# The statistics and the normalisation of the next chunk, moved to other places in the vector engine's order

## The chip, the cores and the metric

The kernel runs on the 8 cores of one Trainium2 chip. Each core works on one of the 8 sequences of the batch, with the same program and the same weights; no core waits for another. The metric is the device time of the slowest core in microseconds (us). A core has TensorE (PE, matmuls and transposes), VectorE (DVE), ScalarE (ACT), GpSimd (POOL) and SyncE (SP, which issues most transfers). Each runs its own list of instructions in order, and they meet at semaphores.

## The reference

For one sequence x of 4096 rows by 1024 columns there are two layers, each `x = x + s * silu(g)`:

```
xn = layernorm(x)
# layer 0
k, v = xn @ Wk.T, xn @ Wv.T ; r = sigmoid(xn @ Wr.T) ; kv = k * v
wkv[t] = state + exp(time_first) * kv[t] ; state = decay * state + kv[t]
s = (r * wkv) @ Wo.T
g = (silu(xn @ w_gate.T / 127) * (xn @ w_up.T / 127)) @ w_down.T / 127     # hidden 3072
x = x + s * silu(g) ; xn = layernorm(x)
# layer 1
d = differences of neighbouring rows of xn, normed; softmax of 2 * cosine with 512 guidance rows
s = weighted mean over the 8 last of (0.6 * d + 0.4 * softmax @ guidance)
g = xn @ ternary(weight).T * scale
out = x + s * silu(g)
```

## The kernel before

The sequence goes through in 8 chunks (`c` = 0 to 7) of 512 rows, four tiles of 128 rows each. x of a chunk lies in one of two buffers, `xa` for even and `xb` for odd chunks (`xcur`; the other is `xnext`). A chunk is, in PE's order:

1. `ln_apply(xcur, 0, xn0T, rstd0)`: for each of the four tiles DVE writes the normalised tile to `xnt` (one buffer), PE transposes it in eight steps to `pt`, DVE copies `pt` to `xn0T`.
2. `kvr` three times: k, v and r by 64 matmuls each; ACT takes k out, DVE takes v, ACT takes r with tanh into `trs`.
3. On DVE: k * v, the recurrence as eight scans, sixteen operations for wkv, and one of 4096 columns into `trs`. Meanwhile PE goes on with `up`, whose results DVE also casts out of `pa` and `pb` (to `up_sb`, in `argB`), and then with `gate`, which ACT takes out with silu; twice each, for half of the hidden columns.
4. The output matmuls by `wo`, the down matmuls by `wd` with the first layer's sum into `xcur`, and for each tile a square on ACT and a sum on DVE (`ln_sq_tile`).
5. `ln_finish(32)` and `ln_apply(xcur, 32, xn1T, rstd1)` for the second layer, the row differences, and `tile_pipeline` over four tiles (the last tile of the chunk before, and three of this one). Each ends with silu on ACT, a product on POOL, a sum on DVE (`tg`, in `argA`) and the store of the output by SP.
6. The passage to the next chunk, on DVE: the copy of one column of `mwb4`; the four sums of the next chunk's x, with ACT's squares beside them; `ln_finish(0)`; and the carry copies, lines 1021 to 1024, of what the next chunk needs from this one: `deprev`, `xn1last`, `xn1Tprev`, `x1prev`. The last of them sets `carry_v[c]`.

`ln_finish(off)` (lines 464 to 490) waits for DVE's and ACT's counters as they stand, makes four small operations for the mean and four for the variance on DVE, then ln and exp on ACT for the reciprocal root. The next `ln_apply` waits for that exp.

The weights come from memory anew in each chunk, through two buffers of 3 MB, `ring0` and `ring1`, by loads that SP issues in the order of the code. At the head of chunk `c`, before the load of `wk_i`, SP's list has the load of x for chunk `c + 1` (lines 754 to 763). It waits for all stores so far and for `carry_v[c - 1]`, since its target is the buffer that chunk `c - 1` worked in. Chunk 7 has no such load. Chunk 0 also converts the weights and prepares the second layer's, and so is far longer than the others.

In the rows, all instructions carry line 53, that of the recorder. `argA` stands for `argA1` and `argA2`, `mwb` for `mwb4`. The passages of the text are named by the two chunks, as 2/3.

Of the kernel before, what the change touches and what calls it, by code (L numbers as in the profile page):

```python
# [10 lines left out]
AF = mybir.ActivationFunctionType  # L11
ALU = mybir.AluOpType
AX = mybir.AxisListType.X
# [46 lines left out]
def _r(t, pat, **kw):  # L60
    return t.rearrange(pat, **kw)
# [57 lines left out]
def build_fused(T=512):  # L119
    NT = T // 128  # L120
    NCH = S // T
# [40 lines left out]
    xn0T = sbt("xn0T", [128, DB, T], BF16)  # L162
# [28 lines left out]
    xnt = sbt("xnt", [128, D], BF16)  # L191
    stats = sbt("stats", [128, 64], F32)
    statL = sbt("statL", [128, 40], F32)
    mwb4 = sbt("mwb4", [128, 8], BF16)
# [37 lines left out]
    for s_ in ("mi", "x0", "x1s", "w0", "w1", "g0", "g1", "gc", "gl", "c0", "c1", "t", "v", "a", "st"):  # L232
        sem[s_] = es.enter_context(nc.semaphore(s_))
    sem_mi, sem_t, sem_v, sem_a, sem_st, sem_gc = (
        sem["mi"], sem["t"], sem["v"], sem["a"], sem["st"], sem["gc"])
    sem_x = [sem["x0"], sem["x1s"]]
# [5 lines left out]
    R = Rec()  # L242
    E = {k: R.eng(k) for k in ENGS}
# [3 lines left out]
    def psum_use(key):  # L247
        g = psum_guard.get(key)
        if g is not None:
            E["tensor"].wait(g[0], g[1])  # L250

    def psum_set(key, sm, count):
        psum_guard[key] = (sm, count)
# [3 lines left out]
    def buf_use(eng, name):  # L257
        g = buf_guard.get(name)
        if g is not None:
            E[eng].wait(g[0], g[1])  # L260

    def buf_set(name, sm, count):
        buf_guard[name] = (sm, count)
# [7 lines left out]
    for (dst, srcp) in [(identb[:], ident_d), (cvec[:], cvec_d),  # L271
# [15 lines left out]
                        _inc=(sem_x[0], 16))  # L287
    x_ld = {0: (0, R.bump("x0", 16))}
# [166 lines left out]
    def ln_sq_tile(xcur, j, off, sqslot):  # L455
        cs = off + 8 * j
        sqs_ = sq4[:, sqslot, :] if sqslot < NT else sq4[:, 2 + (sqslot - NT), :]
        E["scalar"].activation(sqs_, xcur[:, j, :], AF.Square,
                               accum_out=stats[:, cs + 1:cs + 2], _inc=(sem_a, 1))
        E["vector"].reduce_sum(stats[:, cs + 0:cs + 1], xcur[:, j, :], axis=AX,  # L460
                               _inc=(sem_v, 1))
        return R.bump("a"), R.bump("v")

    def ln_finish(off):
        E["vector"].wait(sem_v, R.val("v"))
        E["vector"].wait(sem_a, R.val("a"))
        for j in range(NT):
            cs = off + 8 * j
            kw = {} if j < NT - 1 else {"_inc": (sem_v, 1)}
            E["vector"].tensor_scalar(stats[:, cs + 2:cs + 3], stats[:, cs + 0:cs + 1],  # L470
                                      -1.0 / D, None, ALU.mult, **kw)
        v_mneg = R.bump("v")
        E["vector"].wait(sem_v, v_mneg)
        for j in range(NT):
            cs = off + 8 * j
            kw = {} if j < NT - 1 else {"_inc": (sem_v, 1)}
            E["vector"].scalar_tensor_tensor(stats[:, cs + 3:cs + 4],
                                             stats[:, cs + 0:cs + 1],
                                             stats[:, cs + 2:cs + 3],
                                             stats[:, cs + 1:cs + 2],  # L480
                                             ALU.mult, ALU.add, **kw)
        v_var = R.bump("v")
        E["scalar"].wait(sem_v, v_var)
        var_cols = _r(stats[:, off:off + 8 * NT], "p (j k) -> p j k", j=NT)[:, :, 3:4]
        E["scalar"].activation(var_cols, var_cols, AF.Ln, scale=1.0 / D,
                               bias=cvec[:, 0:1], _inc=(sem_a, 1))
        a_ln = R.bump("a")
        E["scalar"].wait(sem_a, a_ln)
        E["scalar"].activation(var_cols, var_cols, AF.Exp, scale=-0.5, _inc=(sem_a, 1))
        return R.bump("a")  # L490

    def ln_apply(xcur, off, xnT, a_rstd):
        E["vector"].wait(sem_a, a_rstd)
        xnT_done = None
        for j in range(NT):
            cs = off + 8 * j
            E["vector"].tensor_scalar(xnt[:], xcur[:, j, :], stats[:, cs + 2:cs + 3],
                                      stats[:, cs + 3:cs + 4], ALU.add, ALU.mult,
                                      _inc=(sem_v, 1))
            v_apply = R.bump("v")  # L500
            E["tensor"].wait(sem_v, v_apply)
            psum_use("pt")
            for i in range(DB):
                kw = {} if i < DB - 1 else {"_inc": (sem_t, 1)}
                E["tensor"].transpose(pt[:, i * 128:(i + 1) * 128],
                                      xnt[:, i * 128:(i + 1) * 128], identb[:], **kw)
            t_tp = R.bump("t")
            E["vector"].wait(sem_t, t_tp)
            E["vector"].tensor_copy(xnT[:, :, j * 128:(j + 1) * 128],
                                    _r(pt[:], "p (i t) -> p i t", i=DB),  # L510
                                    _inc=(sem_v, 1))
            xnT_done = R.bump("v")
            psum_set("pt", sem_v, xnT_done)
        return xnT_done
# [218 lines left out]
    def tile_pipeline(tiles, v_stats, v_rden):  # L733
        n = len(tiles)
        st = {0: tile_dots(0, tiles[0][0], v_stats)}
        ti = {0: tile_gw(0, st[0][0])}
        for idx in range(n):
            sl = pt_seq[0] % 2
            v_bw = tile_t2blend(idx, sl, ti[idx], st[idx][1])
            if idx + 1 < n:  # L740
                st[idx + 1] = tile_dots(idx + 1, tiles[idx + 1][0], v_stats)
            dcm, x1src, xnTsrc, mmat, use_prev, out_rows = tiles[idx]
            tile_numf1(idx, sl, dcm, x1src, xnTsrc, mmat, use_prev, out_rows,
                       v_rden, v_bw)
            if idx + 1 < n:
                ti[idx + 1] = tile_gw(idx + 1, st[idx + 1][0])
            pt_seq[0] += 1

    sq_fc = {}
    rstd0 = None  # L750
    for c in range(NCH):
        xcur = xa if c % 2 == 0 else xb
        xnext = xb if c % 2 == 0 else xa
        if c + 1 < NCH:
            E["sync"].wait(sem_st, R.val("st"))
            if c - 1 in carry_v:
# [5 lines left out]
                _inc=(sem_x[par], 16))  # L762
            x_ld[c + 1] = (par, R.bump("x%d" % par if par == 0 else "x1s", 16))

        if c == 0:
# [3 lines left out]
            for j in range(NT):  # L769
                ln_sq_tile(xcur, j, 0, j)  # L770
            rstd0 = ln_finish(0)
        xn0T_done = ln_apply(xcur, 0, xn0T, rstd0)
        E["tensor"].wait(sem_v, xn0T_done)

        def kvr(w_int, mode, dst):
            cv = None if c > 0 else w_int
# [63 lines left out]
                                         ALU.mult, _inc=(sem_v, 1))  # L840
        s0_done = R.bump("v")

        E["vector"].wait(sem_st, R.val("st"))
        for q in range(2):
            colr = slice(q * HID // 2, (q + 1) * HID // 2)
# [28 lines left out]
            for hb in range(HQ):  # L874
# [11 lines left out]
                elif q >= 1:  # L886
# [3 lines left out]
                                       _inc=(sem_a, 1))  # L890
# [4 lines left out]
                                       _inc=(sem_v, 1))  # L895
# [39 lines left out]
        for j in range(NT):  # L935
            key, reg = pregs[j % 3]
            psum_use(key)
            for hb in range(HB):
                wdv = wdv0 if hb < HQ else wdv1
                hbl = hb % HQ  # L940
                for h2 in range(2):
# [11 lines left out]
                                   _inc=(sem_a, 1))  # L953
# [11 lines left out]
                                             _inc=(sem_v, 1))  # L965
# [9 lines left out]
            emit_l1_prep()  # L975

        rstd1 = ln_finish(32)
        xn1T_done = ln_apply(xcur, 32, xn1T, rstd1)
        E["vector"].wait(sem_v, xn1T_done)
        if c > 0:  # L980
# [8 lines left out]
        tiles = []  # L989
# [9 lines left out]
        for idx, tl in enumerate(tiles):  # L999
# [1 line left out]
        v_stats = stats_batch(len(tiles))  # L1001
        v_rden = dens_batch(len(tiles), v_stats, c == 0)
        tile_pipeline(tiles, v_stats, v_rden)
        E["vector"].wait(sem_v, R.val("v"))
        E["vector"].tensor_copy(mwb4[:, 0:1], mwb4[:, len(tiles):len(tiles) + 1],
                                _inc=(sem_v, 1))
        R.bump("v")

        if c + 1 < NCH:
            xnx = xb if c % 2 == 0 else xa  # L1010
            E["scalar"].wait(sem_x[x_ld[c + 1][0]], x_ld[c + 1][1])
            E["vector"].wait(sem_x[x_ld[c + 1][0]], x_ld[c + 1][1])
            for j in range(NT):
                if j >= 2:
                    E["scalar"].wait(sem_a, sq_fc[j - 2])
                sq_fc[j] = ln_sq_tile(xnx, j, 0, NT + (j % 2))[0]
            rstd0 = ln_finish(0)

        tlast = R.val("t")
        E["vector"].wait(sem_t, tlast)  # L1020
# [76 lines left out]
```

How the kernel before makes its waits and increments, by code:

```python
    def wait(self, sem, val):  # L44
        if val > 0:
            self._rec.prog[self._name].append(lambda e: e.wait_ge(sem, val))
# [5 lines left out]
            def fn(eng, attr=attr, args=args, kwargs=kwargs, _inc=_inc):  # L52
                ins = getattr(eng, attr)(*args, **kwargs)
                if _inc is not None:
                    ins.then_inc(*_inc)
```

## Time and profile before

| | |
|---|---|
| median of 3 runs | 2979.67 us (2977.68 to 2984.16) |
| the profiled execution's own time | 2977.25 us |
| its span on the slowest core (core 6) | 2975.6 us, 23817 instructions |
| spans of the 8 cores | 2958.2 to 2975.6 us |
| PE busy | 1958.9 us, 66% |
| DVE busy | 979.1 us, 33% |
| ACT busy | 516.3 us, 17% |
| POOL busy | 148.8 us, 5% |
| table loads on ACT | 64, 1283 ns each |
| chain that ended last | PE 57%, DVE 15%, DMA 13%, issue 7%, ACT 5%, POOL 3% |

The shares of busy time are means over stages with different limits. The chain is the better guide: followed back from the last instruction, it is on PE for 57% of the span, and for most of the rest PE waits for DVE or for a transfer. A chunk from 1 on takes about 344 us (the key stage starts at 899.71, 1244.16, 1586.43 and 1930.55 us). Times in the rows are microseconds from the start of the span.

### The profile page before, as it was taken

The page shows a single profiled execution, that of the slowest core. Times are in us where ns is not written, and L with a number is a line of the kernel's source. Part 1 is how long each engine was busy: PE and PEld are TensorE (multiplying, and loading weights), DVE is VectorE, ACT ScalarE, POOL GpSimd, SP SyncE. Part 2 cuts the span into 40 slices and gives each one's busy share as a digit, 9 for nine tenths or more (in the row PEclk, how much of TensorE's full clock was granted, in tenths as well). Part 3 has the DMA queues.
Part 4 walks back from the last instruction along what each step waited for, and adds up shares of the span by engine and source line. Part 5 has one row for each costly group of instructions (what it writes and reads, how often), then busy time and mean ns, then how long its engine had stood idle before and what let it go on. Part 6 is the DMA issues. An engine that isn't in the chain of part 4 may idle for free.

```text
span 2975.6 us, 23817 instructions; the slowest of 8 cores (2958.2 to 2975.6 us)
## 1 busy us (share of the span) xinstructions
PE 1958.9 (66%) x8591; PEld 881.1 (30%) x8759; DVE 979.1 (33%) x1533; ACT 516.3 (17%) x817; POOL 148.8 (5%) x83
## 2 busy tenths in 40 slices
PE   3783404698548975588656984489656885479744
PEld 1331202243213432233323432134222332134321
DVE  1420223341334223352325313342233523353132
ACT  1010231211221111211212111211121112211121
POOL 0000100000010010000100000000100000100100
PEclk9897756799768986799778996699877997789967
DMA  7999120432014310244004320234103430133200
GB/s 176 198 214 209 57 85 15 159 131 113 1 53 173 130 69 14 112 143 156 1 21 181 138 85 7 106 117 152 43 15 127 166 118 0 46 152 113 85 7 29
DMA packets 64500, 291.39 MB, mean 98 GB/s; under 512 B 2945, under 2 KB 3458, under 8 KB 58242
## 3 DMA queue, kind: packets, MB, share of 16 engines
q1 hardware_dynamic: 50322, 252.10, 22.8%
q0 software_dynamic: 14064, 37.75, 7.0%
q8 instruction: 73, 1.20, 0.2%
q14 instruction: 41, 0.34, 0.0%
HBM read 273.07 MB, written 44.04 MB: 107 GB/s over the span
## 4 chain that ended last, share of the span: by engine, by line
PE 57%; DVE 15%; DMA 13%; issue 7%; ACT 5%; POOL 3%; DVEq 0%; SPq 0%; ACTq 0%; POOLq 0%
PE pa L53 26%; PE pb L53 20%; PE pc L53 7%; DVE argA L53 5%; DVE argC L53 3%; DMA ring<-wk_i 3%; PE pt L53 3%; DMA ring<-wgT 3%; DMA ring<-wd_i 2%; POOL argA L53 2%; DVE stats L53 2%; ACT argA L53 2%; ACT L53 1%; DVE bw L53 1%; DMA ring<-wdT 1%
## 5 line engine op out<-in xcount | busy, mean ns | idle before, releaser
L53 PE MATMUL pa<-xn0T,ring 128*128 128x512 bf16 x2258 | 569.4, 395 | 115.7 <-DVE argB L53 49.6
L53 PE MATMUL pb<-xn0T,ring 128*128 128x512 bf16 x2254 | 553.5, 386 | 3.7 <-issue 1.3
L53 PEld LDWEIGHTS pa<-xn0T,ring 128*128 128x128 bf16 x2304 | 229.3, 100 | 406.3 <-issue 154.2
L53 PEld LDWEIGHTS pb<-xn0T,ring 128*128 128x128 bf16 x2304 | 230.1, 100 | 288.3 <-issue 28.6
L53 PE MATMUL pt<-identb,xnt 128*128 128x128 bf16 x512 | 64.7, 306 | 357.1 <-DVE xnt L53 357.1
L53 PE MATMUL pa<-ring,argA 128*128 128x512 bf16 x752 | 180.2, 399 | 112.4 <-DMA ring<-wd_i 72.3
L53 ACT ACTIVATE argC<-pa 128x512 bf16<-128x512 f32 (+1 forms) x112 | 73.7, 658 | 911.4 <-PE pa L53 910.3
L53 PE MATMUL pa<-guidb,argA 128*128 128x512 bf16 x248 | 108.5, 614 | 161.4 <-DVE argA L53 161.4
L53 DVE TENSOR_TENSOR argA<-argC,argB 128x512 bf16<-128x512 bf16 x192 | 81.7, 425 | 265.9 <-ACT argC L53 265.9
L53 PEld LDWEIGHTS pt<-identb,xnt 128*128 128x128 bf16 x512 | 49.5, 138 | 375.0 <-issue 375.0
L53 ACT ACT_TABLE_LOAD x64 | 82.1, 1283 | 447.9 <-PE pd L53 140.3
L53 DVE CAST argB<-pa 128x512 bf16<-128x512 f32 (+1 forms) x112 | 86.0, 767 | 181.6 <-PE pa L53 181.6
L53 PEld LDWEIGHTS pa<-ring,argA 128*128 128x128 bf16 x768 | 77.7, 102 | 213.6 <-issue 132.3
L53 DVE CAST argB<-pb 128x512 bf16<-128x512 f32 (+1 forms) x112 | 85.9, 767 | 132.5 <-PE pb L53 132.5
L53 POOL TENSOR_TENSOR argA<-argA 128x1024 f32<-128x1024 f32 x32 | 67.8, 2120 | 854.2 <-ACT argA L53 854.2
L53 POOL TENSOR_TENSOR argC<-argB,argC 128x1024 bf16<-128x1024 bf16 x16 | 33.9, 2122 | 1515.4 <-ACT argC L53 1515.4
L53 PE MATMUL pc<-wl_tern,argA 128*128 128x512 bf16 x377 | 99.3, 419 | 1.1 <-issue 0.9
L53 PEld LDWEIGHTS pa<-guidb,argA 128*128 128x128 bf16 x256 | 32.3, 135 | 215.8 <-issue 214.9
L53 ACT ACTIVATE argC<-pb 128x512 bf16<-128x512 f32 (+1 forms) x104 | 65.5, 630 | 143.5 <-PE pb L53 142.4
L53 PE MATMUL pt<-identb,argA 128*128 128x128 bf16 x352 | 42.1, 280 | 67.6 <-DVE guidb L53 28.6
L53 DVE CAST argC<-pa 128x512 bf16<-128x512 f32 x32 | 22.1, 692 | 190.9 <-PE pa L53 190.9
L53 PE MATMUL pc<-ring,argA 128*128 128x512 bf16 x376 | 83.8, 379 | 0.4
(133 smaller groups left out, 1723.4 us busy)
## 6 DMA issues: line engine op xcount, KB each, us to landing
ring<-wu_i SPq DMA_DIRECT2D x14, 3072.0 KB, 11.3
ring<-wg_i SPq DMA_DIRECT2D x14, 3072.0 KB, 11.1
ring<-wd_i SPq DMA_DIRECT2D x14, 3072.0 KB, 9.9
out<-argA SPq DMA_DIRECT2D x32, 512.0 KB, 2.6
ring<-wk_i SPq DMA_DIRECT2D x7, 2048.0 KB, 13.4
ring<-wv_i SPq DMA_DIRECT2D x7, 2048.0 KB, 17.7
ring<-wr_i SPq DMA_DIRECT2D x7, 2048.0 KB, 7.7
ring<-wo_i SPq DMA_DIRECT2D x7, 2048.0 KB, 8.0
```

Of the source, the lines that this page charges most:

```text
L53: ins = getattr(eng, attr)(*args, **kwargs)
```

## The change

Three things move; no operation is added or taken away, but the squares on ACT in chunks 1 to 6 now write to `xnt` and follow each other with a wait each.

- In chunks 1 to 6 the sums and squares of the next chunk's x stand behind the recurrence, ahead of `up`. In chunk 0 they stay where they were.
- In chunks 1 to 6 `ln_finish(0)` for the next chunk stands between `ln_finish(32)` and `ln_apply(xcur, 32, ...)`.
- In chunks 0 to 6 `ln_apply` for the next chunk stands at the end of the chunk, ahead of the `mwb4` copy and the carry copies, where it was behind them.

```diff
@@ -769 @@
-        xn0T_done = ln_apply(xcur, 0, xn0T, rstd0)
-        E["tensor"].wait(sem_v, xn0T_done)
+            xn0_ap = ln_apply(xcur, 0, xn0T, rstd0)
+        E["tensor"].wait(sem_v, xn0_ap)
@@ -840 @@
         s0_done = R.bump("v")
+        if 0 < c < NCH - 1:
+            E["scalar"].wait(sem_x[x_ld[c + 1][0]], x_ld[c + 1][1])
+            E["vector"].wait(sem_x[x_ld[c + 1][0]], x_ld[c + 1][1])
+            buf_use("scalar", "xnt_sq")
+            sqh = None
+            for j in range(NT):
+                if j > 0:
+                    E["scalar"].wait(sem_a, sqh)
+                E["scalar"].activation(xnt[:], xnext[:, j, :], AF.Square,
+                                       accum_out=stats[:, 8 * j + 1:8 * j + 2],
+                                       _inc=(sem_a, 1))
+                sqh = R.bump("a")
+                E["vector"].reduce_sum(stats[:, 8 * j:8 * j + 1], xnext[:, j, :],
+                                       axis=AX, _inc=(sem_v, 1))
+                R.bump("v")
+            buf_set("xnt_sq", sem_a, sqh)
@@ -975 @@
         rstd1 = ln_finish(32)
+        if 0 < c < NCH - 1:
+            rstd0 = ln_finish(0)
         xn1T_done = ln_apply(xcur, 32, xn1T, rstd1)
@@ -1001 @@
         tile_pipeline(tiles, v_stats, v_rden)
-        E["vector"].wait(sem_v, R.val("v"))
-        E["vector"].tensor_copy(mwb4[:, 0:1], mwb4[:, len(tiles):len(tiles) + 1],
-                                _inc=(sem_v, 1))
-        R.bump("v")
-
-        if c + 1 < NCH:
+        if c == 0:
...
             rstd0 = ln_finish(0)
+        if c + 1 < NCH:
+            xn0_ap = ln_apply(xnext, 0, xn0T, rstd0)
+        E["vector"].wait(sem_v, R.val("v"))
+        E["vector"].tensor_copy(mwb4[:, 0:1], mwb4[:, len(tiles):len(tiles) + 1],
+                                _inc=(sem_v, 1))
+        R.bump("v")
```

DVE at the passage from chunk 1 to 2, before, from the sum of the last output tile on; `xa` is the next chunk's x:

```order
L53 TENSOR_TENSOR argA<-argA,xb 128x1024
L53 COPY mwb<-mwb 128x1
L53 TENSOR_REDUCE stats<-xa 128x1 x4
L53 TENSOR_SCALAR stats<-stats 128x1 x4
L53 SCALAR_TENSOR_TENSOR stats<-stats 128x1 x4
L53 COPY deprev<-argA 128x1024
L53 COPY xn1last<-argA 128x8
L53 COPY xn1Tprev<-argA 128x1024
L53 COPY x1prev<-xb 128x1024
L53 TENSOR_SCALAR xnt<-xa,stats 128x1024
L53 COPY xn0T<-pt 128x8x128
```

The same place after the change (of the four pairs of `xnt` and `xn0T` the first stands):

```order
L53 TENSOR_TENSOR argA<-argA,xb 128x1024
L53 TENSOR_SCALAR xnt<-xa,stats 128x1024
L53 COPY xn0T<-pt 128x8x128
...
L53 COPY mwb<-mwb 128x1
L53 COPY deprev<-argA 128x1024
L53 COPY xn1last<-argA 128x8
L53 COPY xn1Tprev<-argA 128x1024
L53 COPY x1prev<-xb 128x1024
L53 CAST argC<-pa 128x512
```

The sums and small operations are gone, and the eight operations of `ln_apply` stand ahead of the carry copies; the first cast of v follows those directly.

DVE in the middle of chunk 2, the end of the recurrence and the first casts of `up` (`xb` is the next x):

```order
 L53 COPY zcarry<-argA 128x8
 L53 SCALAR_TENSOR_TENSOR trs<-trs,argC 128x4096
+L53 TENSOR_REDUCE stats<-xb 128x1 x4
 L53 CAST argB<-pa 128x512
 L53 CAST argB<-pb 128x512
```

The four sums now stand between the last operation of the recurrence and the first cast. DVE before the second layer's normalisation, in chunk 1:

```order
 L53 SCALAR_TENSOR_TENSOR xb<-argB,xb 128x1024
 L53 TENSOR_REDUCE stats<-xb 128x1
+L53 TENSOR_SCALAR stats<-stats 128x1 x4
+L53 SCALAR_TENSOR_TENSOR stats<-stats 128x1 x4
 L53 TENSOR_SCALAR stats<-stats 128x1 x4
 L53 SCALAR_TENSOR_TENSOR stats<-stats 128x1 x4
```

Eight small operations come in. The orders of PE and of SP are the same row for row.

## Rows read from the trace of the kernel before

**Rows 1.** Chain of waits, passage from chunk 2 to 3: start us, us, what
```profile
1230.54 13.38 DMA ring<-wk_i
```

**Rows 2.** Timeline, same passage: start us, us, engine, line, operation [idle before it <-releaser]
```profile
1218.84 1.05 ACT L53 ACTIVATE argB<-xb 128x1024 bf16<-128x1024 f32 x1
...
1221.37 1.23 DVE L53 TENSOR_TENSOR argA<-argA,xa 128x1024 f32<-128x1024 f32 x1 [7.47 <-POOL argA L53]
...
1222.80 4.60 DVE L53 TENSOR_REDUCE stats<-xb 128x1 f32<-128x1024 f32 x4
...
1228.54 0.42 DVE L53 COPY deprev<-argA 128x1024 bf16<-128x1024 bf16 x1
...
1229.29 0.68 DVE L53 COPY x1prev<-xa 128x1024 f32<-128x1024 f32 x1
...
1230.06 0.39 SPq L53 DMA_DIRECT2D xa<-x  x1
...
1230.71 0.81 DVE L53 TENSOR_SCALAR xnt<-xb,stats 128x1024 bf16<-128x1024 f32 x1 [0.73 <-ACT stats L53]
...
1241.24 0.69 DVE L53 COPY xn0T<-pt 128x1024 bf16<-128x1024 bf16 x1 [1.37 <-PE pt L53]
1244.16 3.57 PE L53 MATMUL pa<-xn0T,ring 128*128 128x512 bf16 x8 [3.02 <-DMA ring<-wk_i]
...
1250.51 1.89 PE L53 MATMUL pa<-xn0T,ring 128*128 128x512 bf16 x8
```

**Rows 3.** Waits, SP's and PE's: waiter <- awaited: us in total, times, longest
```profile
SPq L46 <- DVE x1prev L53: 27.6, 6, 4.7
...
PE pa L53 <- DVE argB L53: 49.6, 7, 7.3
PE pa L53 <- DMA ring<-wk_i: 22.6, 6, 6.2
```

**Rows 4.** Timeline, passage from chunk 6 to 7
```profile
2596.67 1.23 DVE L53 TENSOR_TENSOR argA<-argA,xa 128x1024 f32<-128x1024 f32 x1 [7.74 <-POOL argA L53]
...
2598.39 0.39 SPq L53 DMA_DIRECT2D ring<-wk_i  x1
...
2606.01 0.81 DVE L53 TENSOR_SCALAR xnt<-xb,stats 128x1024 bf16<-128x1024 f32 x1 [0.73 <-ACT stats L53]
...
2617.59 3.57 PE L53 MATMUL pa<-xn0T,ring 128*128 128x512 bf16 x8 [1.16 <-DVE xn0T L53]
```

**Rows 5.** Timeline, passage from chunk 0 to 1
```profile
537.03 0.68 DVE L53 COPY x1prev<-xa 128x1024 f32<-128x1024 f32 x1
...
538.45 0.81 DVE L53 TENSOR_SCALAR xnt<-xb,stats 128x1024 bf16<-128x1024 f32 x1 [0.73 <-ACT stats L53]
...
555.40 1.06 PE L53 MATMUL pa<-xn0T,ring 128*128 128x512 bf16 x2 [6.17 <-DMA ring<-wk_i]
```

**Rows 6.** Timeline, middle of chunk 3, end of the recurrence
```profile
1289.30 0.60 ACT L53 ACTIVATE trs<-pb 128x512 bf16<-128x512 f32 x1 [1.13 <-PE pb L53]
...
1299.71 1.01 PE L53 MATMUL pa<-xn0T,ring 128*128 128x512 bf16 x2 [7.04 <-DVE argB L53]
```

**Rows 7.** DMA issues, x at 2/3 and `wk_i` at 6/7: KB each, us to landing
```profile
xa<-x SPq DMA_DIRECT2D x1, 2048.0 KB, 9.0
...
ring<-wk_i SPq DMA_DIRECT2D x1, 2048.0 KB, 8.2
```

**Rows 8.** Timeline, chunk 2, before the second layer's normalisation
```profile
1112.28 0.34 DVE L53 TENSOR_SCALAR stats<-stats 128x1 f32<-128x1 f32 x4 [0.17 <-DVE stats L53]
1112.73 0.61 DVE L53 SCALAR_TENSOR_TENSOR stats<-stats 128x1 f32<-128x1 f32 x4
...
1116.49 1.01 PE L53 MATMUL pt<-identb,xnt 128*128 128x128 bf16 x8 [10.59 <-DVE xnt L53]
```

**Rows 9.** Timeline, chunk 3, r stage
```profile
1276.65 1.28 ACT L53 ACT_TABLE_LOAD   x1 [14.94 <-PE pa L53]
...
1278.69 1.89 PE L53 MATMUL pa<-xn0T,ring 128*128 128x512 bf16 x8 [0.39 <-ACT trs L53]
```

## The prediction

> **What bounds the kernel now.** I read the chain of waits first, around the passage from chunk 2 to chunk 3, because the change works at such passages and in the middle of a chunk. It shows the passage as a chain of vector engine (DVE) work, and then one transfer: the load of the key weights `wk_i`, 13.38 us from 1230.54 to 1243.92, and nothing else until TensorE (PE) starts the key stage [rows 1]. The timeline of the same stretch gives the order of the rest. DVE finishes the last output tile at 1222.60, sums the next x (4.60 us), runs the small statistics, makes the four carry copies (1228.54 to 1229.97) and only then starts on the normalised x. The sync engine (SP) issues the load of x for the chunk after next at 1230.06, 0.09 us behind the last carry copy. The `wk_i` load stands behind that one in SP's order [rows 2]. So SP is held by the carry, and the list of waits says the same for 6 passages: 27.6 us in which SP waited for `x1prev` after everything else it wanted was there [rows 3]. The normalisation (`ln_apply`: DVE scales a tile, PE transposes it, DVE copies it out, four times) runs from 1230.71 to 1241.93 beside the load and is over 2 us before it. PE waits for the load, 6 times in the execution [rows 2, 3]. The reader is to see that today two things start at the carry, 11.2 us of normalisation and 13.4 us of load, and that the longer one decides.
>
> The last passage, 6 to 7, differs. Chunk 7 loads no x, so SP has nothing to wait for: `wk_i` is issued at 2598.39 and is there 8.2 us later, at 2606.6, while the normalisation runs from 2606.01 and PE follows it at 2617.59 [rows 4, 7].
>
> In the middle of a chunk, after the r matmuls, PE stands 7.04 us until DVE comes out of the recurrence with its queue of long operations and casts the first `up` result. This happens 7 times, once per chunk from 1 on, 49.6 us in all [rows 3, 6]. DVE is the bound there, with no slack at all.
>
> **The change, part by part.**
>
> (a) Passages 1/2 to 5/6, five of them. Removed from DVE's stretch between the last tile and the carry are the four sums and the small operations, 1222.80 to 1228.54. Put into it is the whole `ln_apply`. Behind the last tile (end 1222.60) the first scaling can start at 1222.70, since its statistics are long there. Four rounds take what they take now, from 1230.71 to the end of the last copy, 1241.24 + 0.69 = 1241.93, so 11.22 us [rows 2]. They end at 1233.92. The wait for DVE's own last write and the `mwb4` copy add 0.2 us, and the carry copies 1.43 us (1228.54 to 1229.97). The carry is then out at 1235.6 instead of 1229.97, **5.6 us later**. SP issues x, 0.5 us later `wk_i`, and 13.4 us after that PE starts: at 1249.8 instead of 1244.16. The normalised x has then been waiting for 15 us. The two pieces that ran side by side now run one after the other, and that outweighs the 5.7 us of statistics taken out. 5 x 5.6 = +28.0 us.
>
> (b) Passage 0/1. Here the sums stay where they are, and only `ln_apply` moves ahead of the carry. The first scaling still waits for the scalar engine's (ACT) reciprocal root and starts at 538.45; the carry, which now ends at 537.71, comes 11.22 + 0.2 + 1.43 us behind 538.45, at 551.3, and 0.1 us of that was spent before already [rows 5]. **+13.5 us**, once.
>
> (c) Passage 6/7. No carry in SP's way, so here the plan works: the first scaling starts at 2597.9 + 0.1 instead of 2606.01 [rows 4]. **-8.0 us**, once. Next late is the load at 2606.6, and `ln_apply` would end at 2609.2, so it doesn't decide.
>
> (d) The sums of the next x in the middle of chunks 1 to 6. Four reductions stand ahead of the first `up` cast in DVE's queue, 4.60 us as in [rows 2], and PE waits for that cast: its wait goes from 7.0 to 11.6 us. The x has been there since 1230.06 + 9.0 [rows 2, 7], 50 us before, so no wait is added. DVE waits for none of ACT's squares here. ACT makes them behind its last tanh of the r stage (1289.30 [rows 6]), four of 1.05 us [rows 2] with a gap each, done by about 1295.5; its next work is in the gate stage. The bounds are 0 (if PE's restart hung on something else; no row says so) and 5.4 us (if the cast waited for the squares too). I take 4.6: 6 x 4.6 = **+27.6 us**.
>
> (e) The finishing of these statistics now stands between that of the second layer and its normalisation. DVE's eight small operations take from 1112.28 to about 1113.3 today; PE stands idle 10.59 us there until DVE's scaling, so they lie on the path [rows 8]. They begin only after ACT's exponential for the second layer, which that scaling waits for anyway. 6 x 1.0 = **+6.0 us**; bounds 0 and 1.5, with one more fence each. ACT's logarithm and exponential for the first layer run beside `ln_apply`.
>
> Sum: 28.0 + 13.5 - 8.0 + 27.6 + 6.0 = **+67.1 us**. Against the profiled execution's own 2977.25 us that is 3044.3. The median of the runs is 2.4 us above the profiled one, so 3046.8 against that; I forecast 3045.
>
> One thing is left at nothing: the restart of TensorE's clock. After such a pause PE runs at 1.2 GHz (8 matmuls in 3.57 us) and then at 2.4 GHz (8 in 1.73, shown as 1.89 with the modelled end) [rows 2]. It starts slowly after 3.02 us of waiting [rows 2], after 1.16 [rows 4] and after 7.04 [rows 6], so a longer pause has nothing more to take that I can see.
>
> Another is the activation tables. With ln and exp gone from six passages ACT keeps the silu set across them, and the load before tanh goes as well: 12 loads fewer, 1.28 us each [rows 9]. The passage load lay in the DVE stretch that (a) already counts by its ends. At the tanh PE waited 0.39 us for ACT [rows 9], and DVE sets the end of that stage anyway. I put 0 on it. The Trainium skill, "ScalarE: Activation LUTs", section "Table sets: the hidden batching unit", asks to batch activation calls by set, which this change happens to do; by its 2.7 us for a switch the 12 would be 32 us. The load's own row is 1.28 us, and no row shows PE waiting that long for it.
>
> **The rivals.**
>
> *A, the passages gain.* If `wk_i` did not hang on the carry, PE would start the key stage 0.4 us after `ln_apply`, at 1234.3 instead of 1244.16 (-9.9, five times), at 550.4 instead of 555.40 (-5.0), and -8.0 at the last: -62.5, with (d) and (e) +33.6, so 2948. The point from which it decides: SP would have to issue `wk_i` before 1220.9, nearly 10 us before it does. For it speaks the passage 6/7; against it SP's program order, which is unchanged, and the 27.6 us of waits for `x1prev` [rows 3].
>
> *B, the sums are hidden.* If PE had another reason for its 7 us, or DVE had room, (d) is 0: +39.5, 3017. Seven waits of 7 us on DVE's cast speak against it.
>
> *C, colder restarts.* The slow start costs 6.35 us for the first 16 matmuls (1244.16 to 1250.51) instead of 3.46, so 2.9 us. Should the twelve longer pauses (six passages, six `up` stages) each double that, 35 us more: 3079. Nothing in the rows shows such a growth between 1.16 and 7.04 us, but no pause before a stage here is 16 us long.
>
> *D, the tables pay.* If the 12 loads all lay on the path: 12 x 1.28 = 15.4 less, 3029. Rows 9 speak against it.
>
> **How the numbers follow.** Forecast 0.80, A 0.04, B 0.06, C 0.06, D 0.04. The likeliest case alone spans 3034 to 3056: 1 us either way on each of five passages and six chunk middles, and the bounds of (e). The range takes D in and leaves A, B and C out: 3026 to 3062. Within 0.2% (6 us) is what a measurement can't tell from no change. Faster than that is A, 0.04; slower are all the others, 0.95; 0.01 for a mixture of A and D with B that ends near zero.
>
> **What the profile after would show.** For (a), SP's issue of x follows `x1prev` and comes about 13 us behind the last output tile's end (7.5 now), and PE's wait for `wk_i`, 22.6 us in all now, grows to some 100, most of 17 at each of six passages. For (b), the first passage alone is longer by 13 us; for (c), no wait for `wk_i` in the last, and PE there follows `xn0T`. For (d), PE's wait for DVE's `argB` goes from 49.6 to about 77 us. For (e), the gap in front of the second layer's `xnt` grows by 1 us. Of ACT's table loads 12 are gone. The forecast is wrong if PE starts the key stage straight after the transposes in the middle passages, if its wait for the first `up` cast stays at 7 us, or if matmuls behind the pauses stay slow for longer than now.

## The result

The changed kernel takes 3040.91 us (median of 9 runs) against 2978.14 us (median of 10 of the kernel before on the same chip). The ratio is 1.0211, with a 95% interval from 1.0197 to 1.0225: 2.1% slower, 63 us. The forecast was 3045, with 3026 to 3062 as its range. The medians here and below count every execution, some of which were disturbed and are longer (e6's median lies 90 us above its undisturbed ones, e5's 8), while the ratios are of undisturbed executions only, so differences between kernels are taken from the ratios. The profiled execution took 3040.68 us; core 0 is its slowest, with a span of 3039.1 us.

The passage 2/3 on core 0, from the timeline, answers to [rows 2]:

```profile
1245.20 1.23 DVE L53 TENSOR_TENSOR argA<-argA,xa 128x1024 f32<-128x1024 f32 x1 [6.33 <-POOL argA L53]
1246.35 0.81 DVE L53 TENSOR_SCALAR xnt<-xb,stats 128x1024 bf16<-128x1024 f32 x1
...
1256.87 0.69 DVE L53 COPY xn0T<-pt 128x1024 bf16<-128x1024 bf16 x1 [1.37 <-PE pt L53]
1257.66 0.16 DVE L53 COPY mwb<-mwb 128x1 bf16<-128x1 bf16 x1
...
1258.52 0.69 DVE L53 COPY x1prev<-xa 128x1024 f32<-128x1024 f32 x1
1259.29 0.39 SPq L53 DMA_DIRECT2D xa<-x  x1
1259.77 0.46 SPq L53 DMA_DIRECT2D ring<-wk_i  x1
...
1275.18 3.57 PE L53 MATMUL pa<-xn0T,ring 128*128 128x512 bf16 x8 [18.42 <-DMA ring<-wk_i]
```

The first scaling begins as soon as the last output tile is summed (it is shown from 1246.35, as that sum ends), 8 us earlier than before. The normalised x is complete at 1257.56. But x is issued at 1259.29, 12.9 us after the last tile (7.5 before), and PE, which has nothing left but to wait for `wk_i`, waits 18.42 us instead of 3.02. The transfer itself takes 1.8 us longer here than on core 6 in [rows 1] (13.4 us); on core 0 it took 13.6 us at this passage in the kernel before:

```profile
ring<-wk_i SPq DMA_DIRECT2D x1, 2048.0 KB, 15.2
```

The waits of PE and SP over the whole execution, answering to [rows 3] (us in total, times, longest; slowest core of each kernel):

```profile
PE pa L53 <- DMA ring<-wk_i: 108.6, 6, 19.4
PE pa L53 <- DVE argB L53: 79.9, 7, 12.4
...
SPq L46 <- DVE x1prev L53: 68.6, 6, 18.3
```

Both waits that the prediction named have grown, by 86 us and by 30 us, and SP's wait for the last carry copy by 41 us. In the middle of chunk 3 the sums stand on PE's path, as at [rows 6]:

```profile
1329.14 4.59 DVE L53 TENSOR_REDUCE stats<-xa 128x1 f32<-128x1024 f32 x4
1333.65 0.68 DVE L53 CAST argB<-pa 128x512 bf16<-128x512 f32 x1
...
1334.47 1.01 PE L53 MATMUL pa<-xn0T,ring 128*128 128x512 bf16 x2 [12.10 <-DVE argB L53]
```

Ahead of the second layer's normalisation, chunk 2, as at [rows 8], the second set of small operations takes 0.96 us between the end of ACT's exponential and the scaling, and PE's wait is 0.96 us longer:

```profile
1140.18 0.34 DVE L53 TENSOR_SCALAR stats<-stats 128x1 f32<-128x1 f32 x4 [2.08 <-ACT stats L53]
1140.62 0.61 DVE L53 SCALAR_TENSOR_TENSOR stats<-stats 128x1 f32<-128x1 f32 x4
1141.14 0.80 DVE L53 TENSOR_SCALAR xnt<-xa,stats 128x1024 bf16<-128x1024 f32 x1
...
1142.20 1.01 PE L53 MATMUL pt<-identb,xnt 128*128 128x128 bf16 x8 [11.55 <-DVE xnt L53]
```

The first passage (0/1, as at [rows 5]), where PE's wait for `wk_i` is 13.2 us longer (19.36 instead of 6.17), and the last (6/7, as at [rows 4]):

```profile
549.28 0.69 DVE L53 COPY x1prev<-xa 128x1024 f32<-128x1024 f32 x1
...
566.53 3.18 PE L53 MATMUL pa<-xn0T,ring 128*128 128x512 bf16 x7 [19.36 <-DMA ring<-wk_i]
...
2667.23 1.23 DVE L53 TENSOR_TENSOR argA<-argA,xa 128x1024 f32<-128x1024 f32 x1 [7.62 <-POOL argA L53]
2668.38 0.81 DVE L53 TENSOR_SCALAR xnt<-xb,stats 128x1024 bf16<-128x1024 f32 x1
...
2668.96 0.39 SPq L53 DMA_DIRECT2D ring<-wk_i  x1
...
2679.95 3.57 PE L53 MATMUL pa<-xn0T,ring 128*128 128x512 bf16 x8 [1.16 <-DVE mwb L53]
```

In the last passage PE starts 12.72 us after the last tile's sum began; before it was 20.92 (2617.59 - 2596.67). The wait is put down to `mwb`, DVE's operation that came last before; what PE needs is the copy of `xn0T` that ended just ahead of it.

To add up the loss I use one fixed point of each chunk from 1 on, the start of the first of its eight scans, on each core; medians over the eight cores, in us:

| | to chunk 1's scan | chunk to chunk, 1 to 6 | 6 to 7 | to the end | span |
|---|---|---|---|---|---|
| before | 581.1 | 343.66 | 341.82 | 325.6 | 2967.0 |
| after | 594.3 | 354.60 | 339.44 | 325.7 | 3031.6 |
| difference | +13.2 | 5 x 10.94 | -2.4 | 0 | +64.6 |

### The profile page after: what moved, and what is told of

It is laid out like the page before. It is cut to its first block, busy times and chain, and to the rows that moved or that the text cites. A ratio compares the mean times of both kernels' runs of the same rounds, so it can differ in the third digit from the quotient of the medians.

```text
span 3039.1 us, 23817 instructions; the slowest of 8 cores (3016.8 to 3039.1 us)
## 1 busy us (share of the span) xinstructions
PE 1957.0 (64%) x8591; PEld 881.9 (29%) x8759; DVE 978.2 (32%) x1533; ACT 503.6 (17%) x805; POOL 148.9 (5%) x83
## 4 chain that ended last, share of the span: by engine, by line
PE 55%; DVE 16%; DMA 13%; issue 7%; ACT 5%; POOL 3%; DVEq 0%; SPq 0%; ACTq 0%; POOLq 0%
PE pa L53 25%; PE pb L53 19%; PE pc L53 7%; DVE argA L53 4%; PE pt L53 4%; DVE argC L53 3%; DMA ring<-wk_i 3%; DMA ring<-wd_i 2%; POOL argA L53 2%; DMA ring<-wuT 2%; DVE stats L53 2%; ACT argA L53 2%; DMA wu_i<-ring 2%; DVE xnt L53 2%; ACT L53 1%
## 5 line engine op out<-in xcount | busy, mean ns | idle before, releaser
L53 PE MATMUL pa<-xn0T,ring 128*128 128x512 bf16 x2258 | 568.0, 394 | 228.6 <-DMA ring<-wk_i 108.6
L53 PE MATMUL pt<-identb,argA 128*128 128x128 bf16 x352 | 42.5, 282 | 67.9 <-DVE guidb L53 28.6
L53 PE MATMUL pb<-ring,argA 128*128 128x512 bf16 x376 | 83.8, 379 | 0.4
## 6 DMA issues: line engine op xcount, KB each, us to landing
ring<-wg_i SPq DMA_DIRECT2D x14, 3072.0 KB, 11.2
```

The costliest lines, as they stand in the source:

```text
L53: ins = getattr(eng, attr)(*args, **kwargs)
```

## The experiments

The ratio is to the kernel before on the same chip; 0.001 is 3 us. The last column is worked out as in the table above.

| run | median us | ratio | 95% interval | chunk to chunk, 1 to 6 |
|---|---|---|---|---|
| the changed kernel | 3040.9 | 1.0211 | 1.0197 to 1.0225 | 354.60 |
| e1 carry first | 2979.1 | 0.9999 | 0.9985 to 1.0014 | 343.86 |
| e2 apply only | 3053.0 | 1.0251 | 1.0233 to 1.0269 | 356.37 |
| e3 sums in down | 3011.2 | 1.0113 | 1.0095 to 1.0131 | 349.23 |
| e4 finish hidden | 3027.5 | 1.0170 | 1.0154 to 1.0186 | 352.43 |
| e5 weights first | 2950.9 | 0.9901 | 0.9864 to 0.9938 | 337.91 |
| e6 all three | 2997.5 | 0.9765 | 0.9743 to 0.9787 | 333.02 |
| e7 before, weights first | 2958.2 | 0.9935 | 0.9921 to 0.9949 | 341.25 |
| e8 all, SP as before | 2939.1 | 0.9873 | 0.9856 to 0.9890 | 338.04 |
| e9 finish, 1 more | 3049.7 | 1.0235 | 1.0214 to 1.0255 | 354.91 |
| e10 finish, 2 more | 3057.8 | 1.0260 | 1.0244 to 1.0275 | 355.93 |
| e11 all, chunk 0 too | 2900.8 | 0.9738 | 0.9724 to 0.9752 | 332.19 |

**e1: the carry back ahead of the normalisation.**

```diff
-        if c + 1 < NCH:
-            xn0_ap = ln_apply(xnext, 0, xn0T, rstd0)
         E["vector"].wait(sem_v, R.val("v"))
...
         buf_set("de", sem_v, v_carry)
+        if c + 1 < NCH:
+            xn0_ap = ln_apply(xnext, 0, xn0T, rstd0)
```

> The changed kernel, with the mwb4 copy and the carry copies put back ahead of ln_apply in every passage; sums and finishing stay in the middle of the chunk. Theory T (SP issues x and wk_i only after the carry, so ln_apply ahead of the carry puts 11.2 us before the load): the carry is out about 1.7 us behind the last tile, but SP must also wait 2.4 us for the last store, so wk_i is issued 4.9 us earlier than in the kernel before. Five passages -4.9, the last -6.4, the first 0, and +33.6 for the middle of the chunks: 2981 us, some 60 below the changed kernel. Rival C (PE is slow for longer after its pauses, and that is the cost): the up pauses of 12 us are all still there, so at most half of the loss comes back, 3010. Rival L (the load itself is slower in the new place): wk_i keeps its place behind x, little comes back, 3035.

Measured 2979.05 us, ratio 0.9999: by the ratios 63 us come back where 60 were expected. The timeline of the passage 2/3 on core 0:

```profile
1225.43 1.22 DVE L53 TENSOR_TENSOR argA<-argA,xa 128x1024 f32<-128x1024 f32 x1 [6.42 <-POOL argA L53]
...
1226.73 0.33 SPq L53 DMA_DIRECT2D out<-argA  x1
...
1227.62 0.68 DVE L53 COPY x1prev<-xa 128x1024 f32<-128x1024 f32 x1
1228.22 0.81 DVE L53 TENSOR_SCALAR xnt<-xb,stats 128x1024 bf16<-128x1024 f32 x1
...
1229.58 0.39 SPq L53 DMA_DIRECT2D xa<-x  x1
...
1238.74 0.69 DVE L53 COPY xn0T<-pt 128x1024 bf16<-128x1024 bf16 x1 [1.37 <-PE pt L53]
1245.11 3.57 PE L53 MATMUL pa<-xn0T,ring 128*128 128x512 bf16 x8 [6.48 <-DMA ring<-wk_i]
```

The carry ends at 1228.30, and SP then still waits for the store, until 1229.58. The load runs beside the normalisation again. From the start of the last tile's sum to PE's key stage this passage takes 19.7 us (1225.43 to 1245.11), against 30.0 in the changed kernel (1245.20 to 1275.18) and 22.8 before [rows 2]. So the order of two pieces of DVE work, with not one operation more or less, is worth 63 us. Rivals C (3010) and L (3035) are out.

**e2: only the normalisation moved, sums and finishing at the passage.**

> The kernel before, with only ln_apply moved ahead of the carry copies (sums and finishing stay at the passage). Theory T: each of the six passages with a load of x is 13.5 us longer, as I worked out for the first one, the last passage unchanged: +81, 3059 us, slower than the full change. Rival M (the loss of the full change comes from its middle-of-chunk edits): no change, 2978. Rival C: six longer pauses of PE at about +3 each on top of T, 3077.

```diff
             rstd0 = ln_finish(0)
+            xn0_ap = ln_apply(xnext, 0, xn0T, rstd0)
         tlast = R.val("t")
```

Measured 3053.04 us, ratio 1.0251: +75 where 81 were expected. PE's waits in it:

```profile
PE pa L53 <- DMA ring<-wk_i: 102.5, 6, 19.0
...
PE pa L53 <- DVE argB L53: 49.6, 7, 7.3
```

The middle of the chunk is untouched, 49.6 us as in [rows 3], and the whole loss is at the passage: 12.7 us from chunk to chunk (356.37 - 343.66). Rival M is out, and so is C with its 3077: the interval ends at 3058. Of the changed kernel's own edits, those in the middle of the chunk do buy something: with them (354.60) a chunk is 1.8 us shorter than with the moved normalisation alone.

**e3: the sums in the down stage.**

```diff
+            if 0 < c < NCH - 1:
+                E["scalar"].activation(xnt[:], xnext[:, j, :], AF.Square, ...)
+                E["vector"].reduce_sum(stats[:, 8 * j:8 * j + 1], xnext[:, j, :], ...)
             E["scalar"].wait(sem_t, t_down)
             E["scalar"].activation(g0t_j, reg[:], AF.Silu, ...)
```

> The changed kernel, with the four sums and squares of the next x not behind the recurrence but one by one in the down stage, each ahead of DVE's wait for POOL's product, where DVE has stood idle 7.5 us per tile. Theory T: PE's wait for the first up cast goes back from 12.1 to 7 us in chunks 1 to 6, 27.6 us less than the changed kernel, 3013 us, and nothing is paid in the down stage. Rival B (those waits are hidden anyway): 3041 as the changed kernel. Rival C: a shorter pause also gives back slow matmuls, -45, 2996.

Measured 3011.19 us, ratio 1.0113: 29 us less than the changed kernel by the ratios, 27.6 expected. One tile of the down stage, chunk 2, core 0, and PE's wait for the first `up` cast:

```profile
1093.96 1.22 DVE L53 TENSOR_REDUCE stats<-xa 128x1 f32<-128x1024 f32 x1
...
1095.10 1.21 DVE L53 TENSOR_REDUCE stats<-xb 128x1 f32<-128x1024 f32 x1
...
1102.99 1.22 DVE L53 SCALAR_TENSOR_TENSOR xa<-argC,xa 128x1024 f32<-128x1024 bf16 x1 [6.69 <-POOL argC L53]
```

```profile
PE pa L53 <- DVE argB L53: 52.9, 7, 7.9
```

The sum of the next x (`xb`) takes 1.2 of the 7.8 us in which DVE stood idle, and the wait falls from 79.9 to 52.9 us. From the key stage to `up` a chunk takes 54.89 us, as before the change (54.91). Rival B is out, and C's 2996 lies below the interval: behind the recurrence, where DVE is the bound, the same 4.6 us cost 4.6, and here no cost shows.

**e4: the finishing behind the row differences,** where PE's first transposes no longer wait for it:

```diff
-        if 0 < c < NCH - 1:
-            rstd0 = ln_finish(0)
         xn1T_done = ln_apply(xcur, 32, xn1T, rstd1)
...
+        v_de = R.val("v")
+        if 0 < c < NCH - 1:
+            rstd0 = ln_finish(0)
         for idx, tl in enumerate(tiles):
-            tile_pre(tl[0], idx)
+            tile_pre(tl[0], idx, v_de)
```

> The changed kernel, with ln_finish(0) of chunks 1 to 6 not ahead of the second layer's ln_apply but behind the row differences, where DVE waits 1.4 us for PE's first transposes. Theory T: DVE's eight small operations (0.96 us in the profile of the changed kernel, 1140.18 to 1141.14) leave the path, 6 us less, 3035 us. Rival N (something else was late there): 3041, no change. Rival A2 (ACT's ln and exp in the new place delay its squares for the tiles, since DVE's small operations now stand ahead of the first copy): up to 1 us per chunk longer, 3047.

Measured 3027.46 us, ratio 1.0170: by the ratios 12 us less where 6 were expected, but the two intervals leave 6 to 18. Rivals N and A2 (3041 and 3047) are out. The profile gives 2.2 us per chunk (354.60 - 352.43), 13 us for six. Stage by stage (means over 8 cores and chunks 2 to 5, from PE's first instruction of each), `up` to the second layer's transposes is 0.81 us shorter, the four first transposes of the tiles 0.35, the tile stage 0.39, and 0.57 lie between the normalisation's first transpose and `up`. The edit's own part is clear: PE's wait ahead of the second layer's transposes goes from 11.62 back to 10.59 us in these means. The 0.35 are a second effect of my edit: the later tiles' transposes now wait for one thing less, 14.2 instead of 16.0 us over the execution (`PE pt <- DVE argB`, changed kernel first):

```profile
PE pt L53 <- DVE argB L53: 16.0, 15, 1.2
```

```profile
PE pt L53 <- DVE argB L53: 14.2, 15, 0.9
```

The 0.39 and 0.57, 1.0 us per chunk, I can't assign to the edit; e9 and e10 ask whether the cost is out of proportion.

**e5: the weights ahead of x in SP's list.**

```diff
-        if c + 1 < NCH:
-            E["sync"].wait(sem_st, R.val("st"))
...
         k_done = kvr(wk_i, "s_copy", kbf)
         v_done = kvr(wv_i, "v_copy", vbf)
+        if c > 0 and c + 1 < NCH:
+            E["sync"].wait(sem_st, R.val("st"))
...
```

> The changed kernel, with one edit in SP's list: from chunk 1 on the load of x stands behind those of wk_i and wv_i instead of ahead. DVE and PE are untouched. Theory T: SP has nothing to wait for before wk_i but the last output tile, as in the passage 6/7; the load is there about 8 us after it, before ln_apply ends, and PE follows xn0T. Five passages -9.9, the first -5.0, the last -8.0 against the kernel before, +33.6 for the middle: 2948 us, faster than before. Rival L (PE would wait for something else at the passage, such as wv_i or the slower shared transfer): part of it only, 2980 to 3000. Rival C: pauses at the passage shrink from 17 to 3 us, so beyond T another -15, 2933.

Measured 2950.91 us, ratio 0.9901, which is 2949 us, with an interval from 2938 to 2960: some 92 us less than the changed kernel, and faster than the kernel before. Theory T said 2948; rivals L (2980 to 3000) and C (2933) lie outside. The passage on core 0:

```profile
1211.36 1.23 DVE L53 TENSOR_TENSOR argA<-argA,xa 128x1024 f32<-128x1024 f32 x1 [6.62 <-POOL argA L53]
...
1213.08 0.39 SPq L53 DMA_DIRECT2D ring<-wk_i  x1
...
1224.08 3.57 PE L53 MATMUL pa<-xn0T,ring 128*128 128x512 bf16 x8 [1.15 <-DVE mwb L53]
...
1225.45 0.38 SPq L53 DMA_DIRECT2D xa<-x  x1
```

The waits of PE and SP in it, over the whole execution:

```profile
PE pa L53 <- DMA ring<-wk_i: 1.4, 1, 1.4
...
SPq L46 <- DVE x1prev L53: 67.9, 6, 18.1
```

SP waits for the carry as long as in the changed kernel, 67.9 us, but nobody waits for what stands behind it: PE's wait for the key weights goes from 108.6 to 1.4 us. So the key weights were late through their place in SP's list. The passage 6/7 had this form already in the kernel before.

**e7: the same edit on the kernel before.**

> The kernel before with only SP's list changed: from chunk 1 on x is loaded behind wk_i and wv_i. Theory T: the load is hidden, and PE follows xn0T: 1242.3 instead of 1244.16 in five passages, 550.4 instead of 555.40 in the first: -14, 2964 us. So the order of SP's list alone is worth little while the sums stand at the passage; what it is worth beside the moved ln_apply (90 us in e5) comes from the two together. Rival L (the load was never what held the passage up): 2978.

Measured 2958.23 us, ratio 0.9935, -19 where -14 were expected. Rival L (2978) is out. So the edit of the list is worth 19 us beside the old order of DVE and 92 beside the new one: the two changes are not additive, each of them decides what the other is worth.

**e6 and e8: the edits together, with and without SP's.**

> The changed kernel with three edits together: weights before x in SP's list (as in e5), sums and squares of the next x in the down stage (as in e3), finishing behind the row differences (as in e4). Theory T: the terms add, as they lie in different stages: 2951 - 30 - 6 = 2915 us, 2.1% faster than before. Rival S (with the middle pauses shorter, a load becomes the bound: wk_i, wu_i or x): 2930 or more.

> As e6, but with SP's list as it was (x ahead of wk_i) and, so that this hurts least, the carry copies ahead of ln_apply as in e1. Theory T: e1 less the two middle terms, 2979 - 30 - 6 = 2943 us; against e6 it pays for the load that starts behind the store and the carry and lands 4.9 us behind the end of ln_apply. Rival N (the order in SP's list matters only when the carry is late): as e6, 2915 to 2920.

e6 has the ratio 0.9765, some 2908 us, 7 below the expectation, which had counted 6 us for e4's edit where e4 gave 12; PE no longer waits for `wk_i` on the slowest core (on two others once, 1.8 us at most), and no load takes its place (rival S). e8 has 0.9873, 2939 us, 4 below. Between them stand 5.0 us per chunk (338.04 - 333.02), the expected 4.9 by which the load lands after the normalisation. Rival N of e8 is out.

**e9 and e10: the finishing made longer.** `ln_finish(0)` in chunks 1 to 6 makes its eight small operations twice, and three times:

```diff
-            rstd0 = ln_finish(0)
+            rstd0 = ln_finish(0, 1)
```

The second argument, 2 in e10, is how many more times they are made.

> The changed kernel, with the eight small operations of ln_finish(0) in chunks 1 to 6 made twice (same values again), 1.1 us more in DVE's chain ahead of the second layer's normalisation. Open from e4: taking the same operations off the path gave back 2.2 us per chunk where their own time is 1.0. Theory T (they lie on the path and cost their own time): +6 to +7 against the changed kernel, 3047 us. Theory P (what is moved also shifts where TensorE's two clock levels fall in the tile stage, 79.6 or 81.2 us long for the same work): any value between -3 and +16, not in proportion with the next run, and the tile stage differs by about 1.6 us at another granted clock.

> As the run before, with these eight operations made three times, 2.2 us more in the chain per chunk. Theory T: +13, 3054 us, twice the step of the run before. Theory P: not in proportion, and again explained by the length of the tile stage and its clock.

The ratios are 1.0235 and 1.0260, about +7 and +15 us against 1.0211. The intervals of neighbours overlap, so the times alone don't show the proportion. PE's wait ahead of the second layer's transposes does: 11.62 us in the changed kernel, 12.75 and 13.94 here (means over 8 cores and chunks 2 to 5), against 10.59 in e4 and in [rows 8]. In the profiles `up` to the second layer's transposes grows from 163.16 to 164.37 and 165.57 us, 1.2 us a step. Theory T holds for this wait. The whole chunk does not follow it in proportion: the table has +0.3 and +1.3 us. The tile stage, from PE's first matmul with `mwb` to its first transpose for the next chunk, has 80.07, 79.31 and 79.78 us (means), without a pattern that goes with the step, but single passages of one kernel differ by more. In the changed kernel the same work takes 77.9 us at a granted clock of 0.81 and 81.4 us at 0.73 (core 2 and core 0; the clock is third from the right):

```profile
1509.95:1587.84 77.89, 43.43 (x162) 16.92 (x163) 24.01 (x31) 13.99 (x17) 8.48 (x4) 0.81 0.05 21
1877.93:1959.34 81.41, 46.00 (x158) 17.74 (x163) 24.11 (x31) 13.99 (x17) 8.48 (x4) 0.73 0.05 20
```

In e4 the stage lies between 79.4 and 79.9 us on all 8 cores in chunks 2 to 5. So what theory P says of this stage is seen, though it does not grow with the step, and it can hide or double a cost of 1 us per chunk. Which edit brings which clock there stays open, and with it the last microsecond of e4.

**e11: chunk 0 like the others.**

> As e6 (weights first, sums in the down stage, finishing hidden), with chunk 0 treated like the others: its sums for chunk 1 in its down stage too, and nothing left of the statistics at the passage 0/1. Theory T: the passage 0/1 loses the 4.6 us of sums and about 3.4 us of finishing, 8 us less than e6's fast runs at 2907: 2899 us. Rival: the key weights of chunk 1 are then late, which are stored and read back, 2905.

Measured 2900.75 us, ratio 0.9738. The rival's wait does not show: PE has none for `wk_i` on the slowest core, and one of 1.5 us on another. The time to chunk 1's scan falls from 578.9 in e6 to 570.0 us, and this is the fastest kernel here: the three moves of the change, each in a place where nothing is seen to wait for it, together with SP's new order, are 2.6% faster than the kernel before. SP's order alone gave 0.65% (e7), and the sums and the finishing in their new places, with the normalisation behind the carry, 1.3% (e8).

## Why the prediction was right

Step by step, in the prediction's letters:

- (a) Five passages: +5.6 each. With (d) and (e) this made 11.2 us per chunk, and 10.94 was measured. By stages, the tile stage up to the normalisation's first transpose went from 88.32 to 80.07 us, and from there to the key stage from 12.17 to 25.97: together +5.55. The mechanism is shown by e1 and e5, which remove it in two different ways, and by e2, which has it alone.
- (b) The first passage: +13.5, measured +13.2 to chunk 1's scan, and as a type 12.7 per chunk in e2.
- (c) The last passage: -8.0, with (d) and (e) for chunk 6 -2.4 us; measured -2.4.
- (d) 4.6 per chunk. From the key stage to `up` a chunk takes 59.49 us instead of 54.91, +4.58. e3 gives them back (54.89).
- (e) 1.0 per chunk; 0.96 in the rows, 1.03 in the mean of PE's wait (10.59 to 11.62), 0.7 in the stage's mean (163.16 - 162.47), 1.2 for each further set in e9 and e10. e4 gave more than it should have, 12 or 13 us instead of 6: the term is right by PE's wait, and what else that edit freed is only partly known.
- Rival A was wrong because of SP's list, and its condition was right: once `wk_i` was issued behind the last tile, e5 came out at 2949 us by its ratio (2948 forecast for it). In the rival's sum the first passage's 550.4 should be 538.45 + 11.22 + 0.4 = 550.1, which changes nothing.
- Rival C: the pauses grew to 18.4 and 12.1 us, and PE did not restart more slowly. The first 20 us of the key stage and of `up`, before (core 6) and after (core 0), with the count of matmuls behind PE's busy time and the granted clock in the third column from the right:

```profile
1244.00:1264.00 20.00, 19.57 (x77) 8.42 (x80) 0.69 (x1) 4.69 (x8) 0.00 (x0) 0.85 0.29 115
1299.00:1319.00 20.00, 19.02 (x77) 8.25 (x80) 7.38 (x11) 0.00 (x0) 0.00 (x0) 0.86 0.01 5
```

```profile
1275.00:1295.00 20.00, 19.68 (x80) 8.55 (x83) 0.84 (x2) 4.69 (x8) 0.00 (x0) 0.89 0.31 114
1334.00:1354.00 20.00, 19.25 (x82) 8.62 (x85) 7.63 (x12) 0.00 (x0) 0.00 (x0) 0.91 0.00 0
```

  77 matmuls before, 80 and 82 after, at a granted clock that is no lower. These are single restarts. Over 8 cores and the passages 1/2 to 5/6 the first 16 matmuls of the key stage take 5.68 us before and 5.67 after, behind waits of 2.9 and 16.7 us (means; single ones lie between 4.7 and 6.4 in both). At `up` they take 5.53 and 5.15 us, and 5.43 in e4 behind the same 12 us of waiting. I had put nothing on the longer pauses, and they cost nothing; the 0.4 us less at `up` are a part of what my sum was too high.
- Rival D: 12 table loads are gone, two per chunk, and no time beyond what (a) had counted: a chunk came out 0.3 us shorter than forecast, not 2.6. PE's 0.39 us ahead of the r stage went with them (before, then after):

```profile
PE pa L53 <- ACT trs L53: 2.7, 7, 0.4
```

```profile
PE pa L53 <- ACT trs L53: 0.4, 1, 0.4
```

  PE is then done with r earlier and only waits longer for DVE, which is why its wait for `argB` came out at 79.9 us and not at the 77 that I had given as the sign of (d).

The group in the page of the changed kernel (count | busy us, mean ns | idle before):

```profile
L53 ACT ACT_TABLE_LOAD x52 | 66.7, 1283 | 324.5 <-PE pd L53 151.0
```

  By the Trainium skill, "ScalarE: Activation LUTs", section "Table sets: the hidden batching unit", calls should be grouped by set. The trace agrees that this saves loads, 15.4 us of ACT's time by this row; here it bought no time, since DVE and the transfer of `wk_i` set the end of the stages that the loads stood in.
- The sum of 67.1 us was 2.5 above the profiled spans' +64.6 and 4 above the timed +63. Of the 2.5, 1.3 are in the five chunks (11.2 forecast, 10.94 measured), 0.3 in the first passage, and 0.9 is between sums of medians and the median of spans.

What was less exact: I expected PE's wait for `wk_i` to reach some 100 us, and it is 108.6 on the slowest core (93.9 to 113.4 over the eight), because I took the transfer at 13.4 us on every core. It lies between 12.2 and 15.5 us in the median by core, in the kernel before (12.3 to 14.4) as after, and the core that ends last is one of the slow ones.

## What to carry to other kernels

When work is moved ahead of an instruction that another queue waits for, price what stands behind that wait, not only the work that moves: here the normalisation started 8 us earlier, but the transfer behind it was issued 5.4 us later, and the transfer was what PE waited for. An engine with 33% busy time can be the bound at a given place, and the same 4.6 us showed no cost a hundred microseconds later. And an in-order list that loads something nobody needs soon ahead of something urgent hands its wait on; changing that order turned a 2.1% loss into a gain.

## What I had not expected

e7 alone: the list's order was worth 19 us even beside the old DVE order, 5 more than worked out; PE followed `xn0T` in every passage, and a chunk is 2.4 us shorter instead of 1.9. And the slow stretch after a pause differs from one restart to the next, and not by the length of the pause: in [rows 2] the first 16 matmuls after 3.02 us of waiting took 6.35 us, in the changed kernel, after 18.42 us, they took 5.59 (1275.18 to 1280.77), and the means of both kernels are equal there.
